# Last token mixing of a hybrid block in two halves, and the gates of the first mixing ahead of the statistics

### What does this kernel compute?

```python
x = x + toeplitz_mix(layernorm(x), t)        # per channel, causal, by DFT
x = x + mix(layernorm(x), W_r, W_k, W_v, mu_r, mu_k)     # first mixing
x = x + gated_scan(x, ...)                   # gates, states, h = a*h + b over the tokens
x = x + mix(layernorm(x), W_r, W_k, W_v, mu_r, mu_k)     # second mixing

def mix(x, W_r, W_k, W_v, mu_r, mu_k):
    x_prev = concatenate([zeros(B, 1, C), x[:, :-1, :]], axis=1)
    xr = mu_r * x + (1 - mu_r) * x_prev
    xk = mu_k * x + (1 - mu_k) * x_prev
    r = sigmoid(einsum('btc,dc->btd', xr, W_r))
    k_act = square(relu(einsum('btc,dc->btd', xk, W_k)))
    return r * einsum('btc,dc->btd', k_act, W_v)
```

### What was edited?

The last sequence's second mixing (k = 15) no longer runs in the common rounds. Its steps, from the scan's output on, are done for tokens 0 to 255 and 256 to 511 apart, with banks and semaphores of their own for each half: the second half of the scan's output goes to bank 1 instead of 7; 1/std of each half on GpSimd; transposition into banks 6 and 7; keys into 0 and 1; rates into 3 and 5; values into 2 and 4. The final addition of each half is on VectorE instead of GpSimd, and each half has its own store. Apart from that, VectorE gates the first mixing of sequence r-2 ahead of the statistics of sequence r in rounds 2 to 7, where before it did so after the statistics and the real part of the spectrum. The branch with `mix_inputs` that goes from there was never taken (r < 8 and r - 1 >= 8).

```diff
--- before.py
+++ after.py
@@ -509,11 +509,15 @@
                 if b == 0:
                     load_qk(e, b, 1, (0,))
             od = out.rearrange("(n p) c -> p n c", p=P)
-            for b in range(B):
+            for b in range(B - 1):
                 e.wait_ge(s("mixed"), B + b + 1)
                 e.dma_start(od[:, b * NT:(b + 1) * NT, :],
                             x_tile[:, b * T:(b + 1) * T].rearrange("p (n c) -> p n c", c=C)).then_inc(s("out_stored"), 16)
-            e.wait_ge(s("out_stored"), 16 * B)
+            for h in range(2):
+                e.wait_ge(s("half_mixed"), h + 1)
+                some = slice((B - 1) * NT + 2 * h, (B - 1) * NT + 2 * h + 2)
+                e.dma_start(od[:, some, :], x_tile[:, C * some.start:C * some.stop].rearrange("p (n c) -> p n c", c=C)).then_inc(s("out_stored"), 16)
+            e.wait_ge(s("out_stored"), 16 * (B + 1))
 
         @block.gpsimd
         def _(e):
@@ -644,6 +648,15 @@
                         e.drain()
                         e.tensor_tensor(shift_m[:, :], minus_mean_m[:, :], rstd_m[:, :], ALU.mult).then_inc(s("mix_rstd"), 1)
 
+                    def half_rstd(h):
+                        two = slice(2 * h, 2 * h + 2)
+                        e.wait_ge(s("half_var"), h + 1)
+                        if h == 0:
+                            e.wait_ge(s("mix_z"), MIXES - 1)
+                        e.tensor_tensor(rstd_m[:, two], arg_m[:, two], minus_half[:, 0:2], ALU.pow)
+                        e.drain()
+                        e.tensor_tensor(shift_m[:, two], minus_mean_m[:, two], rstd_m[:, two], ALU.mult).then_inc(s("half_rstd"), 1)
+
                     def mix_add(k, q):
                         e.wait_ge(s("mix_gated"), k + 1)
                         xv = x_tile[:, tok(k % B)]
@@ -660,7 +673,7 @@
                     ln_rstd(e, stage, 2, 0)
                     cross(0)
                     imag(0, 0)
-                    for r in range(LAST_ROUND + 1):
+                    for r in range(LAST_ROUND):
                         q = r % 2
                         if r < B:
                             if inside(r + 1):
@@ -676,9 +689,13 @@
                         else:
                             if inside(r - 6):
                                 scan_rstd(r - 6, q)
-                            mix_add(r - 2, q)
                             if r < MIXES:
+                                mix_add(r - 2, q)
+                            if r < MIXES - 1:
                                 mix_rstd(r)
+                    half_rstd(0)
+                    half_rstd(1)
+                    mix_add(MIXES - 2, 0)
 
         @block.tensor
         def _(e):
@@ -1149,18 +1166,56 @@
                         e.wait_ge(s("ch_ready"), MI * b + MI)
                         e.wait_ge(s("x_updated"), B * upd["scan"] + b)
                         for i in range(NT):
+                            rows = bank(1 if b == B - 1 and i >= 2 else 7)[:, C * i:C * i + C]
                             for j in range(MI):
-                                e.matmul(bank(7)[:, C * i:C * i + C], uT[q][:, j, P * i:P * i + P], w_od[:, j, :],
+                                e.matmul(rows, uT[q][:, j, P * i:P * i + P], w_od[:, j, :],
                                          start=(j == 0), stop=False)
                             for j in range(MI):
-                                ins = e.matmul(bank(7)[:, C * i:C * i + C], chT[q][:, j, P * i:P * i + P], w_out[:, j, :],
+                                ins = e.matmul(rows, chT[q][:, j, P * i:P * i + P], w_out[:, j, :],
                                                start=False, stop=(j == MI - 1))
+                            if b == B - 1 and i == 1:
+                                ins.then_inc(s("o_half"), 1)
+                        if b == B - 1:
+                            ins.then_inc(s("o_half"), 1)
+                            return
                         ins.then_inc(s("o_bank"), 1)
 
                     spectrum(1, 1)
                     fold()
                     e.wait_ge(s("scan_weights"), 1)
-                    for r in range(LAST_ROUND + 1):
+                    def half_turn(h):
+                        e.wait_ge(s("half_z"), h + 1)
+                        if h == 0:
+                            e.wait_ge(s("mix_front"), MIXES - 1)
+                        else:
+                            e.wait_ge(s("half_var"), 2)
+                        for i in range(2 * h, 2 * h + 2):
+                            ins = e.transpose(bank((6, 7)[h])[:, P * i:P * i + P], zm[:, i, :], ident[:, :])
+                        ins.then_inc(s("half_turned"), 1)
+
+                    def half_keys(h):
+                        lo, hi = T // 2 * h, T // 2 * (h + 1)
+                        e.wait_ge(s("half_xk"), h + 1)
+                        e.wait_ge(s("u_ready"), MI * B)
+                        e.matmul(bank((0, 1)[h])[:, lo:hi], w_k[:, :], xkT[1][:, lo:hi], start=True, stop=True).then_inc(s("half_k"), 1)
+
+                    def half_rates(h):
+                        e.wait_ge(s("half_xr"), h + 1)
+                        if h == 0:
+                            e.wait_ge(s("mix_rsig"), MIXES - 1)
+                        for i in range(2 * h, 2 * h + 2):
+                            ins = e.matmul(bank((3, 5)[h])[:, C * i:C * i + C], xmT[1][:, P * i:P * i + P], w_r[:, :], start=True, stop=True)
+                        ins.then_inc(s("half_r"), 1)
+
+                    def half_values(h):
+                        e.wait_ge(s("half_kact"), h + 1)
+                        if h == 0:
+                            e.wait_ge(s("mix_gated"), MIXES - 1)
+                        for i in range(2 * h, 2 * h + 2):
+                            ins = e.matmul(bank((2, 4)[h])[:, C * i:C * i + C], kact[1][:, P * i:P * i + P], w_v[:, :], start=True, stop=True)
+                        ins.then_inc(s("half_v"), 1)
+
+                    for r in range(MIXES):
                         q = r % 2
                         if r < B:
                             inverse(r, q)
@@ -1199,6 +1254,15 @@
                                 rates(r - 1, 1 - q)
                             if inside(r - 6):
                                 scan_turn(r - 6, q)
+                    values(MIXES - 2, 0)
+                    half_turn(0)
+                    half_turn(1)
+                    half_keys(0)
+                    half_rates(0)
+                    half_keys(1)
+                    half_rates(1)
+                    half_values(0)
+                    half_values(1)
 
         @block.scalar
         def _(e):
@@ -1403,7 +1467,39 @@
                             e.wait_ge(s("h_ready"), MI * (b - 1) + m + 1)
                         e.activation(bT[m][:, :], bank(4), ACT.Identity, bias=vecs[:, 2, m:m + 1]).then_inc(s("b_free"), 1)
 
-                    for r in range(LAST_ROUND):
+                    def half_norm(h):
+                        e.wait_ge(s("half_rstd"), h + 1)
+                        if h == 0:
+                            e.wait_ge(s("mix_turned"), MIXES - 1)
+                        for i in range(2 * h, 2 * h + 2):
+                            ins = e.activation(zm[:, i, :], x_tile[:, tile(B - 1, i)], ACT.Identity, bias=shift_m[:, i:i + 1],
+                                               scale=rstd_m[:, i:i + 1])
+                        ins.then_inc(s("half_z"), 1)
+
+                    def half_front(h):
+                        e.wait_ge(s("half_turned"), h + 1)
+                        if h == 0:
+                            e.wait_ge(s("mix_r"), MIXES - 2)
+                        lo, hi = T // 2 * h, T // 2 * (h + 1)
+                        e.copy(zT[1][:, 1 + lo:1 + hi], bank((6, 7)[h])[:, lo:hi]).then_inc(s("half_front"), 1)
+
+                    def half_keys(h):
+                        lo, hi = T // 2 * h, T // 2 * (h + 1)
+                        e.wait_ge(s("half_k"), h + 1)
+                        if h == 0:
+                            e.wait_ge(s("mix_v"), MIXES - 2)
+                        e.activation(kact[1][:, lo:hi], bank((0, 1)[h])[:, lo:hi], ACT.Relu)
+                        e.drain()
+                        e.square(kact[1][:, lo:hi], kact[1][:, lo:hi]).then_inc(s("half_kact"), 1)
+
+                    def half_rates(h):
+                        lo, hi = T // 2 * h, T // 2 * (h + 1)
+                        e.wait_ge(s("half_r"), h + 1)
+                        if h == 0:
+                            e.wait_ge(s("mix_gated"), MIXES - 2)
+                        e.activation(rsig[1][:, lo:hi], bank((3, 5)[h])[:, lo:hi], ACT.Sigmoid).then_inc(s("half_rsig"), 1)
+
+                    for r in range(MIXES):
                         q = r % 2
                         if r < B:
                             if inside(r - 7):
@@ -1441,6 +1537,14 @@
                                 gate_sig(r - 7, 1)
                             mix_keys(r - 1, 1 - q)
```

(73 more changed lines are left out.)

### Where does the old version spend its time?

One profiled execution on the slowest core, in us unless ns is written; L12 is line 12 of the kernel. 1 busy time (PEld: TensorE's weight loads), 2 busy tenths in 40 slices (PEclk: granted clock), 3 DMA queues, 4 the chain that ended last, 5 costly groups with the idle time before them and its releaser, 6 DMA issues.

```text
span 709.7 us, 16538 instructions
## 1 busy us (share of the span) xinstructions
PE 588.8 (83%) x6300; PEld 398.5 (56%) x6300; DVE 492.3 (69%) x1377; ACT 396.6 (56%) x716; POOL 265.7 (37%) x385
## 2 busy tenths in 40 slices
PE   1889984556499899999999677499998999999994
PEld 1667762445244454554444457478885666666662
DVE  6998857675756776776641576797875578888762
ACT  4598866420367777877788582025445444444333
POOL 7255566212144253353330231256564223333112
PEclk9999996575589999999999867799999999999997
DMA  9501122002022132131230000000000000000001
GB/s 321 115 2 33 33 91 120 0 1 61 18 57 56 17 68 47 25 69 39 31 70 2 2 1 0 1 0 1 1 1 1 1 0 16 16 15 16 16 15 30
DMA packets 35994, 25.04 MB, mean 35 GB/s; under 512 B 22298, under 2 KB 33116, under 8 KB 35532
## 3 DMA queue, kind: packets, MB, share of 16 engines
q1 hardware_dynamic: 31236, 19.24, 10.1%
q0 software_dynamic: 4032, 4.16, 3.0%
q10 hardware_dynamic: 648, 0.59, 0.3%
HBM read 10.32 MB, written 2.10 MB: 17 GB/s over the span
## 4 chain that ended last, share of the span: by engine, by line
PE 51%; issue 15%; ACT 10%; DVE 9%; POOL 9%; POOLq 3%; DVEq 2%; ACTq 0%
PE ps L895 4%; POOL shared L456 4%; PE ps L1140 4%; PE ps L1070 4%; PE ps L1145 4%; ACT shared L1233 3%; ACT z L400 3%; PE ps L925 3%; PE ps L1153 2%; PE ps L1156 2%; PE ps L1130 2%; PE ps L1131 2%; PE ps L955 2%; PE ps L1113 2%; PE ps L874 2%
## 5 line engine op out<-in xcount | busy, mean ns | idle before, releaser
L1309 ACT ACTIVATE shared<-ps 128x1024 f32<-128x1024 f32 x144 | 144.6, 1024 | 50.8 <-PE ps L874 50.3
L400 ACT ACTIVATE z<-x_tile,shift,rstd 128x128 f32<-128x128 f32 (+1 forms) x160 | 65.5, 483 | 55.5 <-POOL shift L385 51.1
L381 POOL TENSOR_TENSOR rstd<-arg,minus_half 128x4 f32<-128x4 f32 (+1 forms) x40 | 47.2, 1179 | 105.8 <-DVE arg L369 87.6
L895 PE MATMUL ps<-shared 128*32 128x512 f32 (+7 forms) x1024 | 79.2, 417 | 6.8 <-DVE shared L1672 6.7
L456 POOL DMA_DIRECT2D shared<-shared x84 | 48.5, 585 | 52.8 <-PE ps L874 46.8
L874 PE MATMUL ps<-shared 36*64 36x448 bf16 (+7 forms) x1024 | 57.4, 289 | 0.0
L542 POOL TENSOR_TENSOR shared<-shared 128x512 f32<-128x512 f32 x32 | 35.5, 1108 | 40.9 <-ACT shared L1224 40.9
L643 POOL TENSOR_TENSOR shared<-shared,minus_half 128x4 f32<-128x4 f32 x16 | 16.3, 1016 | 89.6 <-DVE shared L1887 89.6
L895 PEld LDWEIGHTS ps<-shared 128*32 128x32 f32 x1024 | 25.5, 109 | 41.8 <-issue 32.1
L1233 ACT ACTIVATE shared<-shared 128x128 f32<-128x128 f32 x128 | 44.4, 497 | 0.0
L1359 ACT ACTIVATE shared<-x_tile,shared 128x128 f32<-128x128 f32 x64 | 26.3, 483 | 29.3 <-POOL shared L645 29.2
(11 more groups left out here) (212 smaller groups left out, 1461.0 us busy)
## 6 DMA issues: line engine op xcount, KB each, us to landing
shared<-shared SPq DMA_DIRECT2D x96, 48.0 KB
shared<-shared POOLq DMA_DIRECT2D x84, 48.0 KB, 3.4
shared<-in_x_blocks SPq DMA_DIRECT2D x4, 512.0 KB, 5.9
x_tile<-in_x SPq DMA_DIRECT2D x1, 2048.0 KB, 10.9
shared<-shared SPq DMA_DIRECT2D x16, 128.0 KB, 2.7
shared<-in_zeros SPq DMA_DIRECT2D x2, 1024.0 KB, 6.2
out_x<-x_tile SPq DMA_DIRECT2D x8, 256.0 KB, 2.3
late<-in_dft_f SPq DMA_DIRECT2D x1, 768.0 KB, 4.7
```

What stands on the lines that cost most here:

```text
L381: ins = e.tensor_tensor(rstd[q][:, 0:k, :], arg[q][:, 0:k, :], minus_half[:, 0:k * NT].rearrange("p (k i) -> p k i", k=k), ALU.pow)
L400: ins = e.activation(z[q][:, i, :], x_tile[:, tile(seq(stage, b), i)], ACT.Identity, bias=shift[q][:, i:i + 1], scale=rstd[q][:, 0, i:i + 1])
L895: ins = e.matmul(bank(4)[32 * i:32 * i + 32, KB * j:T], v_pair[q][:, j, 4 * g + i, :], pr_, start=(j == 0), stop=(j == 4))
L1309: e.activation(dst, src, ACT.Exp, scale=SCALE).then_inc(s("p_ready"), 1)
```

### How long did it take before?

| | before |
|---|---|
| time, median of 3 (lowest to highest) | 711.31 us (711.17 to 713.59) |
| profiled execution: time, span | 711.82 us, 709.7 us |
| mean granted TensorE clock | 0.911 |
| busy: TensorE, VectorE, ScalarE, GpSimd | 83%, 69%, 56%, 37% |
| chain that ended last: TensorE, issue, ScalarE, VectorE, GpSimd | 51%, 15%, 10%, 9%, 9% |

### Faster or slower?

New time over old: 0.9849, so faster.

| | before | after | ratio (95% interval) |
|---|---|---|---|
| first measurement, median (lowest to highest) | 711.24 us (710.83 to 713.59) | 701.17 us (699.87 to 701.57) | 0.9849 (0.9823 to 0.9874) |
| once more | 711.62 us (708.40 to 714.82) | 702.92 us (700.71 to 703.89) | 0.9861 (0.9833 to 0.9888) |
| profiled execution, span | 709.7 us | 697.8 us | |

What follows compares the result with a forecast made beforehand. The prediction took the kernel's last part to be bound by TensorE, except in two places that wait for other engines. It summed 711.3 - 3.2 - 4.5 = 703.6 us, range 700.5 to 707.5.

Steps and rivals of the forecast that it cites:

- the round at 532 us: First mixing: gating ahead of the statistics ends most of TensorE's 3.05 us wait before the next keys; net about -3.2 us.
- the tail: Last sequence's second mixing, serial until now: done in halves, its last addition ends at 702.4 instead of 706.9, -4.5 us.
- the earlier keys: Round at 532 us: with the gate at about 533.5 to 534.2, the next keys start 2.3 us sooner.
- 1.6 us for the clock: Round at 532 us: if an idle of about 0.8 us keeps the clock up, keys gain another 1.6 us.
- The price forecast for the next round: A round later, the input product comes later on VectorE and holds the next gates matmuls for about 0.7 us.
- halving rows: Tail: the -4.5 us was sized by halving the profile's rows, with keys at a clock of 0.51.
- the store: End of the tail: the store's fixed part was said to remain, with 2.8 us from last addition to span's end.
- The last input: Tail: the last input arrives near 698.1 instead of just ahead of the keys at 700.29.
- Normalization: Tail: in halves, normalization, at 694.64 before, starts about 1.2 us sooner.
- The forecast's strongest counter-case: Delays stall TensorE some 1.3 us in six first-mixing rounds, tail clock stays low: about 712 us; within 0.5% 0.08, slower 0.02.

### Why was the prediction right, and where its terms were off?

The kernel went from 711.24 to 701.17 us. The forecast was 703.6 us (700.5 to 707.5), as the sum of two places where TensorE waited for other engines: -3.2 us in the round at 532 us and -4.5 us in the tail. Both places were right. The first measured -3.2 to -3.3 us; the second measured -5.6 us, because two of its terms were too small and one too large. The rest of the 10.1 us, about 1 us, lies outside the stretches that the change acts on; the runs put it down to chance, and once more the median was 702.92 us.

**Main cause: the tail.** The last sequence's second mixing, which little overlaps from its normalization on, runs through the engines one after another. From the transpositions of mixing 14, the mixing before it, to the end it took 24.29 us, and takes 18.66 us in halves: -5.63 us. With the halves alone it took 18.69 us, and the kernel 703.32 us beside 711.15. Split by the starts of its steps in the two traces, counted from those transpositions:

| us | before | after | gained so far |
|---|---|---|---|
| keys start | 14.88 | 11.72 | 3.16 |
| values start | 18.31 | 13.99 | 4.32 |
| last addition ends | 21.53 | 16.40 | 5.13 |
| span ends | 24.29 | 18.66 | 5.63 |

Of these 5.6 us, 1.3 can be had by the clock alone (before with matmuls that nobody reads in the gaps: 23.01 us) and 0.6 by the addition's move off GpSimd alone (23.66 us). The other 3.7 us, about two thirds, are what is left by subtraction: the overlap of the halves with each other and with the mixing before, and 0.5 us of the store. That the three simply add was not tested, nor were the halves at a low clock.

**Second cause: the gates ahead of the statistics.** The gate of a first mixing must be done before TensorE may write the next keys. In round 6 (the one at 532 us), where no further forward transform fills TensorE, it had waited 3.05 us for VectorE's gate; it now waits 0.79. The forecast said 2.3 us for the earlier keys and 1.6 us for the clock; measured are 2.27 (values to keys, 4.11 to 1.84 us) and 1.48 us (keys to the next transposition, 8.98 to 7.50), and with the kernel before and unread matmuls in the gap it was 1.49. The price forecast for the next round, 0.7 us for a product that VectorE now does later, is 0.60: VectorE now waits 0.64 us for round 7's values before it may gate them, and all its work behind that, the product too, moves back. Net 2.27 + 1.48 - 0.60 = 3.15 us against the forecast 3.2. The stretches of this pair of traces give 3.29 us; the 0.14 us more lie ahead of round 6's values and did not come again in the changed kernel run once more. In the rounds before, which TensorE bounds, nothing was lost: from the first inverse transform to round 6's values it is 72.39 us in before, 72.25 in after and 72.40 in after once more.

**The step that was mis-sized is the tail's 4.5 us, which measured 5.63, on two counts.** First, it was worked out by halving rows that ran at the clock of 0.51, as if the new tail would run at that clock too. It ran at 1.00 from the keys to the values in all three executions traced with halves. TensorE's idle times ahead of the transposition and of the keys are 0.36 and 1.64 us in it, where before had 2.18 and 2.98; that these idle times are the cause is borne out by the kernel before, whose tail ran at 1.00 too with unread matmuls in the gaps. The forecast even used this argument for round 6, that a shorter idle time keeps the clock up, and did not carry it to the tail. The Trainium skill, in "TensorE: Matmul & The Clock Gate", section "The HAM clock gate", says that the default state is throttled and activity releases it, and that the point of transition varies between runs. The traces agree on both: 0.5 behind the long idle times and 1.00 with the same gaps filled; and in one execution with the unchanged tail, that of the kernel with the gates alone moved, the clock stayed at 0.50 through the values, which made the tail 25.34 us instead of 24.29.

Second, the store was put down as fixed. With half the bytes behind the last addition, it took 2.26 us from there to the end instead of 2.76: 0.5 us that the sum did not have. The addition's engine is not the reason: on VectorE, with one store of all 512 tokens, it was 2.72 us.

**One term went the other way.** The last input was forecast 2.1 us earlier and came 1.4 us earlier (13.35 us behind the transpositions, against 14.74), because the first half's difference on VectorE took 1.23 us and not 0.42; the last section shows under what. Normalization itself came 1.3 us earlier, against a forecast of 1.2. The full clock made up for it.

**The forecast's strongest counter-case** was that in each of six rounds the later statistics and real part of the spectrum would cost TensorE 1.3 us, and that the tail would stay at the low clock. Neither happened: the statistics and the real part had slack in every round, and the one thing that came too late was the scan's input product in round 7, for 0.60 us.

**What the medians say beyond that.** In eight traces the first inverse transform starts between 457.0 and 461.2 us, with no relation to what was changed behind it. In the first pair of traces it is 2.98 us earlier after the change, of which the first median seems to have caught a part: 10.1 us there, 8.7 us when both were run once more, 8.9 us in the changed stretches. Followed by ScalarE's instructions, which are the same up to there, after is 0.7 us behind before at 147 us, 2.4 us ahead at 185, 1.2 us ahead from 258 to 416, and 3.0 us ahead at 457. In the first of these places the clock came back at another moment: between 145 and 150 us it was 0.50 in before and 1.00 in after, with the same code. That this is what decides the start was not shown: with the halves alone it was 0.50 there too, and the first inverse started at 457.7 us.

### What carries over to other kernels?

The last item of a software pipeline runs alone, so its latency counts in full: cut it in parts that follow one another through the engines, with banks of their own, and count the smaller last store as well. When an idle time of TensorE is shortened, price the work behind it at the clock it will then have, not at the one that the rows show; filling the gap with matmuls that nobody reads, and that fit into it, measures that term by itself. Judge a change of some us by the stretches between instructions that both kernels have: here those of the same code repeated within 0.15 us, but for the tail of before with its late clock, where two medians of the changed kernel lay 1.8 us apart. And in rounds where the bottleneck engine has less work than elsewhere, look at which step of another engine it waits for, and whether steps ahead of that one have slack.

### What did the runs show of the hardware that was not expected?

The first half's difference on VectorE (L2067, 128x256, both inputs in SBUF) started while GpSimd added mixing 14 to x (L663), and ended 0.28 us behind it; the second half's, with GpSimd idle, took a third. The timeline of after:

```profile
688.70 1.27 POOL L663 TENSOR_TENSOR x_tile<-x_tile,shared 128x512 f32<-128x512 f32 x1 [0.88 <-DVE shared L2008]
...
689.02 1.23 DVE L2067 TENSOR_TENSOR shared<-zT 128x256 f32<-128x256 f32 x1 [0.40 <-ACT zT L1484]
...
691.12 0.42 DVE L2067 TENSOR_TENSOR shared<-zT 128x256 f32<-128x256 f32 x1
```

It was 1.22 us in the trace with the halves alone and in that of the changed kernel run once more, each time under the same addition. The Trainium skill, in "SBUF — State Buffer", section "Who interferes with whom", says that a VectorE instruction with two SBUF inputs contends with a GpSimd instruction that reads SBUF, that the shared ports are an exclusive lock, and that the order of issue decides who is blocked. The three traces agree, with 0.8 us lost. A kernel with mixing 14's addition moved out of the way was not tried, but the same can be seen in before, where a VectorE addition of 128x256 that takes 0.43 us elsewhere took 1.47 us. It too ended 0.28 us behind a GpSimd instruction of 128x512 that had started just ahead of it:

```profile
457.74 1.26 POOL L635 TENSOR_TENSOR shared<-shared 128x512 f32<-128x512 f32 x1
457.81 1.47 DVE L1867 TENSOR_TENSOR shared<-shared 128x256 f32<-128x256 f32 x1 [2.59 <-POOL shared L629]
```

Not every GpSimd instruction blocks like this. GpSimd's 1/std of 128x4 took 1.01 us, and a VectorE subtraction of 128x512 with two SBUF inputs that started 0.02 us behind it took 0.73 us, against 0.69 for a difference of that size with GpSimd idle:

```profile
534.61 1.01 POOL L643 TENSOR_TENSOR shared<-shared,minus_half 128x4 f32<-128x4 f32 x1 [0.78 <-DVE shared L1887]
534.63 0.73 DVE L1864 TENSOR_TENSOR shared<-shared 128x512 f32<-128x512 f32 x1
```

GpSimd's 1/std for a half (128x2) took 0.71 us against 1.02 us for 128x4: halving the work does not halve it. And a float32 matmul of 128x128 took 0.23 us at the full clock, as two instructions, where I had reckoned with 0.11 for the run with added matmuls.
